# An attention and mixture-of-experts layer on eight cores: preparation products behind the keys, exponentials turned and copied half by half, a shorter key shift, GpSimd's subtraction behind the shifts

## The chip, the cores and the metric

The kernel runs on the 8 cores of one Trainium2 chip. No core talks to another: each computes 512 tokens of one of four sequences, and for the sums over a sequence reads the other 512 tokens too. The metric is device time in microseconds, from the start of the program to the end of its slowest core. A core has these engines: TensorE (PE in the profile, PEld its weight loads), VectorE (DVE), ScalarE (ACT), GpSimd (POOL) and SyncE (SP), which here only issues DMAs. Each runs its own list of instructions in order and waits on semaphores for the others.

## The reference, cut to what matters

```python
# x: (4, 1024, 256); 16 heads of 16 channels
def attention(x):                                 # applied to layernorm(x), added to x
    q, k, v = x @ Wq.T + bq, x @ Wk.T + bk, x @ Wv.T + bv    # split into heads
    q = softmax(q, axis=-1)                       # over the 16 channels of a head
    k = softmax(k, axis=-2)                       # over the 1024 tokens
    state = einsum('bhnd,bhne->bhde', k, v)       # 16 x 16 per head
    out = einsum('bhnd,bhde->bhne', q, state)     # heads joined again
    out = (out - mean(out)) * rsqrt(var(out) + eps) * ln_g + ln_b
    return out @ Wo.T + bo

def ffn(x):                                       # applied to layernorm(x), added to x
    # 16 experts, 4 picked per token by a gate over groups, each relu(x @ up.T)**2 @ down.T,
    # weighed, plus a shared one of the same kind, four times as wide
    ...
```

## The kernel before, in words

Every engine's program is written out by hand, in one function per engine; the order of the calls at the end of each is the order of its instructions. Nothing is scheduled by a tool, and all order between engines comes from the semaphores in the code.

Precision: a product of float32 numbers is made of three faster ones. Each operand is split into a high part, a rounded copy, and a low part, what is left over. For the weights ACT makes the high part (`f_split_hi`, L623) and GpSimd the low one (`f_split_lo`, L1068). There are 20 chunks of feed-forward weights, 4 shared and 16 experts; SP loads two chunks at a time into one of four slots, and may load into a slot again once GpSimd has split both chunks in it. Chunks 0 to 7 are split ahead of the feed-forward loop, the others in it.

The stages of a core, in order:

- Layer norm of x, transposes on PE (L292), then keys in two halves of 512 tokens (`key`, L302) for both blocks of 128 channels (KC = 2, index c), and queries (`query`, L331).
- Key maxima. DVE takes the maximum of each channel over both halves (`key_top`, L804); `key_shift` makes of the two maxima and the bias the shift for the exponential (L808, L809, L810). Between them DVE adds the bias to the queries and takes their maxima per head (L814, L820).
- Exponentials of the keys on ACT (`k_exponent`, L607): for each block of channels two halves, each with its sum.
- `e_turn` (L366) transposes them on PE, eight 128 by 128 blocks for each block of channels; ACT copies the first half to SBUF and DVE the second (`e_out`, L612 and L852).
- `prepare_wo` (L354, L356): the preparation products, four instructions each, from which DVE centres the output weights (L834) and makes a constant row (L836). They read the output weights scaled by ACT and a small tile made by GpSimd, and the row that comes of them is added to x by GpSimd (L1099).
- `x_by_e` (L374): normalized x times the exponentials, over tokens. There is a block for each half of the tokens and each block of channels, 16 instructions each. `state_sum` (L385) then multiplies by the value weights, and DVE scales the result, masks it by head and adds the value bias (L846, L848). Ahead of these, DVE makes the low parts of the centred output weights (L1016) and of the gate's weights (L1019), and the reciprocals of the exponentials' sums (L840, L841).
- The queries' softmax: GpSimd subtracts the maxima (L1094, one instruction for each half), ACT takes the exponential (L702), DVE the sums and reciprocals (L826, L828), GpSimd multiplies (L1103, two instructions). `q_turn` (L397) transposes them on PE.
- Attention (L403, L412), its layer norm, the output product, the second layer norm, the gate and routing on DVE, and the feed-forward loop, in which PE goes from product to product (L479 up, L521 down). DVE's `ln_var` (L763, L766) and `ln_norm` (L773 to L781) belong to the layer norms, with the roots on ACT (`ln_root`).

PE's order between the keys and the attention is written so:

```python
            query(1)
            key(1)
            e_turn(0)
            prepare_wo()
            x_by_e(0, 0)
            e_turn(1)
            x_by_e(0, 1)
            x_by_e(1, 0)
            q_turn()
```

Of the kernel before, what the change touches and what calls it, by code (L numbers as in the profile page):

```python
# [16 lines left out]
ALU = mybir.AluOpType  # L17
# [27 lines left out]
def layer_kernel(nc, x, weights, rows, columns, identity, masks, out):  # L45
# [16 lines left out]
    with ExitStack() as ctx:  # L62
# [218 lines left out]
        def _(pe):  # L281
# [25 lines left out]
            def key(h):  # L307
                pe.wait_ge(k_w_hi, 1)
                if h == 0:

                    for c in range(KC):
                        key_pass(h, c, w_hi, xT_hi)
                    pe.wait_ge(k_w_lo, 1)
                    for c in range(KC):
                        key_pass(h, c, w_lo, xT_hi)
                    for c in range(KC):
                        key_pass(h, c, w_hi, xT_lo)
                else:
                    for c in range(KC):
                        key_pass(h, c, w_hi, xT_hi)  # L320
                        key_pass(h, c, w_lo, xT_hi)
                        key_pass(h, c, w_hi, xT_lo)
# [24 lines left out]
            def prepare_wo():  # L347

                pe.wait_ge(ones_set, 1)
                pe.wait_ge(gain_done, KC)  # L350
                pe.wait_ge(bias_done, KC)
                pe.wait_ge(xT_lo_done, 2 * KC)
                for k in range(KC):
                    pe.matmul(bank[:, PREP_BANK, 0:C], ones_c[:], o_gain[:, k, :], start=k == 0, stop=k == KC - 1)  # L354
                for k in range(KC):
                    mm = pe.matmul(bank[:, PREP_BANK, C:2 * C], o_bias[:, k, :], raw_o[:, k, :],  # L356
                                   start=k == 0, stop=k == KC - 1)
                mm.then_inc(prep_full, 1)

            def e_turn(c):  # L360
                for j in range(HALVES):

                    pe.wait_ge(e_done, c * HALVES + HALVES)
                    for t in range(OWN):
                        at = j * TOK + t * P
                        mm = pe.transpose(bank[:, E_BANK[c][j], t * P:(t + 1) * P], e_chan[:, c, at:at + P], ident)  # L366
                    mm.then_inc(eT_full, 1)
# [166 lines left out]
            x_turn(1)  # L534
            query(1)
            key(1)
            e_turn(0)
            prepare_wo()
            x_by_e(0, 0)
            e_turn(1)  # L540
            x_by_e(0, 1)
# [41 lines left out]
        def _(act):  # L583
# [20 lines left out]
            def k_exponent(c):  # L604
                act.wait_ge(k_shift, c + 1)
                for h in range(HALVES):
                    a.activation(e_chan[:, c, h * TOK:(h + 1) * TOK], bank[:, K_BANK[h][c], :], ACT.Exp,  # L607
                                 bias=k_top[:, c, 3:4], accum_out=k_sum[:, c, h:h + 1]).then_inc(e_done, 1)
# [87 lines left out]
            f_split_hi(1)  # L696
            f_split_hi(2)
            k_exponent(0)
            k_exponent(1)
            e_out(0)  # L700
            act.wait_ge(q_less, 2)
            a.activation(q_tok[:], q_tok[:], ACT.Exp).then_inc(q_exp, 1)  # L702

            act.wait_ge(centred, KC)
            a.activation(w_hi[:, O_W:O_W + PIECE], o_gain[:].rearrange("p k c -> p (k c)"), ACT.Copy).then_inc(
                o_w_hi, 1)
            e_out(1)
            xe_copy(0)
            f_split_hi(3)
            f_split_hi(4)  # L710
            for c in range(KC):
                act.wait_ge(qT_full, c + 1)
                a.activation(q_chan[:, c, :], bank[:, QT_BANK[c], :], ACT.Copy).then_inc(qT_out, 1)
            xe_copy(1)
            f_split_hi(5)
            for c in range(KC):
                act.wait_ge(oT_full, c + 1)
                a.activation(o_hi[:, c, :], bank[:, OT_BANK[c], :], ACT.Copy).then_inc(oT_hi, 1)
            ln_root("o0")
            f_split_hi(6)  # L720
            ln_root("o1")
            f_split_hi(7)
            ln_root("f0")
            f_apply(0)
            f_high(0)
# [20 lines left out]
        def _(dve):  # L746
# [8 lines left out]
            def then(instruction):  # L755

                done(instruction)
                dve.wait_ge(dve_step, steps[0])
# [46 lines left out]

            def key_shift(c):

                then(v.tensor_tensor(k_top[:, c, 2:3], k_top[:, c, 0:1], k_top[:, c, 1:2], ALU.max))  # L808
                then(v.tensor_tensor(k_top[:, c, 2:3], k_top[:, c, 2:3], b_k[:, c:c + 1], ALU.add))  # L809
                v.tensor_tensor(k_top[:, c, 3:4], b_k[:, c:c + 1], k_top[:, c, 2:3], ALU.subtract).then_inc(k_shift, 1)  # L810

            def q_bias(j):
# [244 lines left out]
        @block.gpsimd  # L1057
        def _(pool):
            g = nc.gpsimd

            def split_lo(name_hi, at, raw, done):
                pool.wait_ge(name_hi, 1)
                g.tensor_tensor(w_lo[:, at:at + PIECE], raw, w_hi[:, at:at + PIECE].bitcast(F32),
                                ALU.subtract).then_inc(done, 1)

            def f_split_lo(j):
                pool.wait_ge(f_w_hi, j + 1)
                g.tensor_tensor(w_lo[:, f_columns(j)], f_raw(j), w_hi[:, f_columns(j)].bitcast(F32),  # L1068
                                ALU.subtract).then_inc(f_w_lo, 1)

            def heads(j):
                return q_tok[:, 2 * j:2 * j + 2, :].rearrange("p t (h d) -> p (t h) d", d=HEAD)

            def of_heads(buffer, j):
                n = 2 * HEADS
                return buffer[:, j * n:(j + 1) * n].unsqueeze(2).broadcast_to([P, n, HEAD])

            pool.wait_ge(xn_dve, 3)
            split_lo(k_w_hi, K_W, raw_k[:], k_w_lo)
            split_lo(q_w_hi, Q_W, raw_q[:], q_w_lo)  # L1080
            pool.wait_ge(columns_in, 16)
            pool.wait_ge(rows_in, 16)
            pool.wait_ge(ones_set, 1)
            for k in range(KC):

                g.tensor_scalar(o_bias[:, k, :], ones_c[:], ln_b[:, k:k + 1], float(C), ALU.mult,
                                ALU.mult).then_inc(bias_done, 1)
            pool.wait_ge(mask_in, 16)
            for c in range(KC):
                g.tensor_tensor(bv_heads[:, c, :], same_head, b_v[:, c * P:(c + 1) * P], ALU.mult).then_inc(bv_done, 1)  # L1090
            f_split_lo(0)
            for j in range(2):
                pool.wait_ge(q_top_done, j + 1)
                g.tensor_tensor(heads(j), heads(j), of_heads(q_top, j), ALU.subtract).then_inc(q_less, 1)  # L1094
                if j == 0:
                    pool.wait_ge(k_shift, KC)
                f_split_lo(j + 1)
            pool.wait_ge(row_done, 1)
            g.tensor_tensor(x_const, x_tok[:, 0:OWN, :], o_row[:].unsqueeze(1).broadcast_to([P, OWN, C]),  # L1099
                            ALU.add).then_inc(const_done, 1)  # L1100
            pool.wait_ge(q_sum_done, 1)
            for j in range(2):
                g.tensor_tensor(heads(j), heads(j), of_heads(q_sum[:, 1, :], j), ALU.mult).then_inc(q_soft, 1)  # L1103
            for j in range(3, CH):
                f_split_lo(j)


# [53 lines left out]
```

## Time and profile before

| what | us |
| --- | --- |
| median of 3 timed runs | 119.68 (118.43 to 119.7) |
| the profiled execution, whole | 118.57 |
| its span, slowest core (core 3) | 116.8 |
| spans of all cores | 113.8 to 116.8 |
| PE busy on core 3 | 105.5 |
| DVE busy | 82.1 |
| ACT busy | 50.5 |
| GpSimd busy | 36.8 |

The span runs from a core's first instruction to its last; what the profiled execution takes beyond it lies ahead of and behind the span. The profile shows one execution. Busy times are sums over stages with different limits, so the table tells how full each engine is, not which one a stage waits for. Matmuls overlap, so that two that stand in one row may take less than the sum of their times. The clock that TensorE was granted is a share of full speed.

### The profile page before, as it was taken

What the parts mean: (1) busy time and instruction counts of PE and PEld (TensorE: products, weight loads), DVE (VectorE), ACT (ScalarE), POOL (GpSimd) and SP (SyncE); (2) the same over time, 40 slices, a digit from 0 to 9 for tenths busy, and PEclk for the clock granted to TensorE, in tenths of its full rate; (3) what the DMA queues carried; (4) which work ended last, traced back from release to release, by engine and by line L of the source; (5) the groups of instructions that cost most, each with busy time, mean ns of one, the idle gap of its engine ahead of it and who ended that gap; (6) DMA issues with size and microseconds to landing.
All of it is one profiled execution on the core that took longest, in us unless ns stands there. A gap on an engine that the chain in (4) does not pass through costs nothing.

```text
span 116.8 us, 1697 instructions; the slowest of 8 cores (113.8 to 116.8 us)
## 1 busy us (share of the span) xinstructions
PE 105.5 (90%) x588; PEld 89.7 (77%) x588; DVE 82.1 (70%) x204; ACT 50.5 (43%) x104; POOL 36.8 (32%) x35
## 2 busy tenths in 40 slices
PE   6987999299999799599996999999999999999990
PEld 6974788188998479489984978888888888888860
DVE  0489999964994789982499375679966777777531
ACT  4145259482265253153495957153643322222200
POOL 0004724491995413300000176354744530000000
PEclk9999999958999999999999999999999999999998
DMA  2999994023004250140000029989509100000004
GB/s 92 171 263 277 306 347 181 0 36 143 0 0 130 65 173 0 28 152 0 0 6 0 11 48 126 281 232 358 222 0 314 45 0 0 0 0 6 0 0 180
DMA packets 4072, 12.24 MB, mean 105 GB/s; under 512 B 592, under 2 KB 848, under 8 KB 3680
## 3 DMA queue, kind: packets, MB, share of 16 engines
q1 hardware_dynamic: 3920, 12.06, 35.1%
q8 instruction: 5, 0.08, 0.3%
q10 hardware_dynamic: 144, 0.07, 0.2%
q14 instruction: 3, 0.02, 0.1%
HBM read 11.57 MB, written 0.56 MB: 104 GB/s over the span
## 4 chain that ended last, share of the span: by engine, by line
PE 62%; DVE 26%; DMA 4%; ACT 3%; issue 2%; SPq 0%
PE bank L521 23%; PE bank L479 19%; PE bank L374 6%; DMA x_tok<-x 4%; PE bank L366 2%; DVE xT_lo L799 2%; DVE root L773 2%; DVE xn L785 2%; DVE stats L792 2%; PE bank L444 2%; DVE k_top L804 2%; PE bank L470 2%; DVE x_tok L873 2%; PE bank L354 1%; ACT e_chan L607 1%
## 5 line engine op out<-in xcount | busy, mean ns | idle before, releaser
L1068 POOL TENSOR_TENSOR w_lo<-raw_f,w_hi 128x512 fp32r<-128x512 f32 x20 | 26.1, 1308 | 44.2 <-ACT w_hi L623 42.4
L654 ACT ACTIVATE xT_hi<-bank 128x512 fp32r<-128x512 f32 x20 | 12.0, 599 | 25.3 <-DVE bank L967 23.7
L974 DVE TENSOR_TENSOR xT_lo<-bank,xT_hi 128x512 fp32r<-128x512 f32 x20 | 13.6, 682 | 2.7 <-ACT xT_hi L654 2.6
L479 PE MATMUL bank<-f_hi,w_hi 128*128 128x512 f32 (+1 forms) x46 | 13.3, 370 | 0.0
L479 PE MATMUL bank<-f_hi,w_lo 128*128 128x512 f32 (+1 forms) x46 | 12.9, 362 | 0.0
L479 PE MATMUL bank<-f_lo,w_hi 128*128 128x512 f32 (+1 forms) x46 | 12.9, 362 | 0.0
L521 PE MATMUL bank<-xT_hi,w_hi 128*128 128x512 f32 x40 | 12.6, 392 | 0.0
L521 PE MATMUL bank<-xT_hi,w_lo 128*128 128x512 f32 x40 | 12.5, 389 | 0.0
L521 PE MATMUL bank<-xT_lo,w_hi 128*128 128x512 f32 x40 | 12.5, 389 | 0.0
L623 ACT ACTIVATE w_hi<-raw_f 128x512 fp32r<-128x512 f32 x20 | 12.1, 622 | 0.0
L967 DVE SCALAR_TENSOR_TENSOR bank<-bank,e_chan 128x512 f32<-128x512 f32 x16 | 11.2, 699 | 0.5
L285 PE MATMUL bank<-ones_c 128*128 128x128 f32 x66 | 10.6, 332 | 1.1 <-DVE eps_c L978 1.1
L285 PEld LDWEIGHTS bank<-ones_c 128*128 128x128 f32 x66 | 10.2, 246 | 1.1 <-DVE eps_c L978 1.1
L479 PEld LDWEIGHTS bank<-f_lo,w_hi 128*128 128x128 f32 x46 | 8.2, 188 | 1.4
L479 PEld LDWEIGHTS bank<-f_hi,w_lo 128*128 128x128 f32 x46 | 8.2, 188 | 1.3
L963 DVE SCALAR_TENSOR_TENSOR e_chan<-bank,xn 128x512 f32<-128x512 f32 x8 | 5.5, 687 | 4.9 <-PE bank L479 2.8
L479 PEld LDWEIGHTS bank<-f_hi,w_hi 128*128 128x128 f32 x46 | 8.0, 189 | 1.1
L521 PEld LDWEIGHTS bank<-xT_hi,w_hi 128*128 128x128 f32 x40 | 7.4, 188 | 1.7 <-ACT xn L671 0.3
L521 PEld LDWEIGHTS bank<-xT_hi,w_lo 128*128 128x128 f32 x40 | 7.5, 188 | 1.6
L521 PEld LDWEIGHTS bank<-xT_lo,w_hi 128*128 128x128 f32 x40 | 7.5, 188 | 1.6
L963 DVE SCALAR_TENSOR_TENSOR e_chan<-bank,e_tok 128x512 f32<-128x512 f32 x8 | 5.5, 689 | 4.2 <-PE bank L479 3.4
L374 PE MATMUL bank<-e_tok,xn 128*128 128x128 f32 x64 | 7.6, 275 | 0.0
(141 smaller groups left out, 170.4 us busy)
## 6 DMA issues: line engine op xcount, KB each, us to landing
raw_f<-weights SPq DMA_DIRECT2D x10, 512.0 KB, 8.6
e_tok<-g_dram SPq DMA_DIRECT2D x2, 1024.0 KB, 8.2
x_tok<-x SPq DMA_DIRECT2D x4, 256.0 KB, 5.7
xn<-g_dram SPq DMA_DIRECT2D x1, 1024.0 KB, 8.7
xn<-g_dram SPq DMA_DIRECT2D x1, 512.0 KB, 6.3
out<-x_tok SPq DMA_DIRECT2D x2, 256.0 KB, 2.1
row_c<-rows SPq DMA_DIRECT2D x1, 392.0 KB, 8.3
raw_k<-weights SPq DMA_DIRECT2D x1, 256.0 KB, 6.3
```

What stands on the lines that cost most here:

```text
L285: pe.matmul(bank[:, at, 0:P], ones_c[:], ones_c[:], start=True, stop=True)
L366: mm = pe.transpose(bank[:, E_BANK[c][j], t * P:(t + 1) * P], e_chan[:, c, at:at + P], ident)
L374: mm = pe.matmul(bank[:, XE_BANK[c][k], c * P:(c + 1) * P], xn[:, t, k * P:(k + 1) * P], e_tok[:, t, c * P:(c + 1) * P], start=t == 0, sto ...
L444: mm = pe.matmul(bank[:, GATE_BANK, t * 2 * E:(t + 1) * 2 * E], part[:, k, t * P:(t + 1) * P], gate_parts[:, k].rearrange("p n e -> p (n e)"),
L479: mm = pe.matmul(bank[:, HID_BANKS[j % len(HID_BANKS)], tokens], w[:, at:at + P], a[:, k, tokens], start=n == 0, stop=n == 3 * KC - 1)
L521: mm = pe.matmul(bank[:, DOWN_BANKS[c], :], w[:, col:col + P], part[:, j % HB, :], start=j == 0 and n == 0, stop=j == CH - 1 and n == 2)
L623: a.activation(w_hi[:, f_columns(j)], f_raw(j), ACT.Copy).then_inc(f_w_hi, 1)
L654: a.activation(y_hi[:, j % HB, :], y, ACT.Copy).then_inc(y_hi_done, 1)
L963: v.scalar_tensor_tensor(out=u[:, j % HB, :], in0=hid, scalar=0.0, in1=g_of(e), op0=ALU.max, op1=ALU.mult).then_inc(weighed, 1)
L967: v.scalar_tensor_tensor(out=bank[:, Y_BANKS[j % YR], :], in0=hid, scalar=0.0, in1=u[:, j % HB, :], op0=ALU.max, op1=ALU.mult).then_inc(ro ...
L974: v.tensor_tensor(y_lo[:, j % HB, :], bank[:, Y_BANKS[j % YR], :], y_hi[:, j % HB, :].bitcast(F32), ALU.subtract).then_inc(y_lo_done, 1)
L1068: g.tensor_tensor(w_lo[:, f_columns(j)], f_raw(j), w_hi[:, f_columns(j)].bitcast(F32), ALU.subtract).then_inc(f_w_lo, 1)
```

## The change

On PE `prepare_wo` goes ahead of `e_turn(0)`, and `e_turn` waits for the exponentials of the half that it transposes, no longer for both. On ACT the copy of the first half's transposes goes between the two blocks' exponentials, and the weight splits of chunks 3 to 7 each move one place up. DVE's `key_shift` takes the larger maximum and adds the bias in one instruction with two scalar operands. GpSimd waits for both key shifts ahead of its first subtraction, does both subtractions in a row, the queries' multiplication ahead of the sum of x and the constant row, and waits for both states ahead of the split of chunk 6.

```diff
             def e_turn(c):
                 for j in range(HALVES):
-                    pe.wait_ge(e_done, c * HALVES + HALVES)
+                    pe.wait_ge(e_done, c * HALVES + j + 1)
...
             key(1)
+            prepare_wo()
             e_turn(0)
-            prepare_wo()
             x_by_e(0, 0)
...
             k_exponent(0)
+            e_out(0)
             k_exponent(1)
-            e_out(0)
             act.wait_ge(q_less, 2)
             a.activation(q_tok[:], q_tok[:], ACT.Exp).then_inc(q_exp, 1)
+            f_split_hi(3)
...
             xe_copy(0)
-            f_split_hi(3)
             f_split_hi(4)
+            f_split_hi(5)
...
             xe_copy(1)
-            f_split_hi(5)
+            f_split_hi(6)
...
             ln_root("o0")
-            f_split_hi(6)
+            f_split_hi(7)
             ln_root("o1")
-            f_split_hi(7)
             ln_root("f0")
...
             def key_shift(c):
-                then(v.tensor_tensor(k_top[:, c, 2:3], k_top[:, c, 0:1], k_top[:, c, 1:2], ALU.max))
-                then(v.tensor_tensor(k_top[:, c, 2:3], k_top[:, c, 2:3], b_k[:, c:c + 1], ALU.add))
+                then(v.tensor_scalar(k_top[:, c, 2:3], k_top[:, c, 0:1], k_top[:, c, 1:2], b_k[:, c:c + 1], ALU.max,
+                                     ALU.add))
...
             f_split_lo(0)
+            pool.wait_ge(k_shift, KC)
             for j in range(2):
                 pool.wait_ge(q_top_done, j + 1)
                 g.tensor_tensor(heads(j), heads(j), of_heads(q_top, j), ALU.subtract).then_inc(q_less, 1)
-                if j == 0:
-                    pool.wait_ge(k_shift, KC)
-                f_split_lo(j + 1)
-            pool.wait_ge(row_done, 1)
-            g.tensor_tensor(x_const, x_tok[:, 0:OWN, :], o_row[:].unsqueeze(1).broadcast_to([P, OWN, C]),
-                            ALU.add).then_inc(const_done, 1)
+            for j in (1, 2):
+                f_split_lo(j)
             pool.wait_ge(q_sum_done, 1)
             for j in range(2):
                 g.tensor_tensor(heads(j), heads(j), of_heads(q_sum[:, 1, :], j), ALU.mult).then_inc(q_soft, 1)
+            pool.wait_ge(row_done, 1)
+            g.tensor_tensor(x_const, x_tok[:, 0:OWN, :], o_row[:].unsqueeze(1).broadcast_to([P, OWN, C]),
+                            ALU.add).then_inc(const_done, 1)
             for j in range(3, CH):
+                if j == 6:
+                    pool.wait_ge(state_done, KC)
                 f_split_lo(j)
```

How the instructions stand on an engine, with - for the kernel before and + for the changed one. First PE, from the last key products to the second block's transposes:

```order
 L302 MATMUL bank<-xT_hi,w_lo 128x512 x2
 L302 MATMUL bank<-xT_lo,w_hi 128x512 x2
-L366 MATMUL bank<-ident_c,e_chan 128x128 x8
 L354 MATMUL bank<-o_gain,ones_c 128x256 x2
 L356 MATMUL bank<-raw_o,o_bias 128x256 x2
+L366 MATMUL bank<-ident_c,e_chan 128x128 x8
 L374 MATMUL bank<-e_tok,xn 128x128 x8
 L366 MATMUL bank<-ident_c,e_chan 128x128 x8
```

The preparation products now follow the key products directly, and the transposes of the first block's exponentials follow them.

ACT, from the first weight splits to the copy of the second block's transposes; line numbers of the changed kernel are one or two higher:

```order
 L623 ACTIVATE w_hi<-raw_f 128x512 x3
-L607 ACTIVATE e_chan,k_sum<-bank,k_top 128x512 x4
+L607 ACTIVATE e_chan,k_sum<-bank,k_top 128x512 x2
 L612 ACTIVATE e_tok<-bank 128x4x128
+L607 ACTIVATE e_chan,k_sum<-bank,k_top 128x512 x2
 L702 ACTIVATE q_tok<-q_tok 128x1024
-L705 ACTIVATE w_hi<-o_gain 128x512
+L623 ACTIVATE w_hi<-raw_f 128x512
+L706 ACTIVATE w_hi<-o_gain 128x512
 L612 ACTIVATE e_tok<-bank 128x4x128
```

The copy of the first transposes has moved between the exponentials, and a weight split stands behind the queries' exponential.

GpSimd, from the first chunk's split to the last one's; L1094 and L1095 subtract the maxima, L1103 and L1100 multiply, L1099 and L1102 make the sum of x and the row:

```order
 L1068 TENSOR_TENSOR w_lo<-raw_f,w_hi 128x512
-L1094 TENSOR_TENSOR q_tok<-q_tok,q_top 128x512
-L1068 TENSOR_TENSOR w_lo<-raw_f,w_hi 128x512
-L1094 TENSOR_TENSOR q_tok<-q_tok,q_top 128x512
-L1068 TENSOR_TENSOR w_lo<-raw_f,w_hi 128x512
-L1099 TENSOR_TENSOR x_tok<-x_tok,o_row 128x1024
-L1103 TENSOR_TENSOR q_tok<-q_tok,q_sum 128x512 x2
+L1095 TENSOR_TENSOR q_tok<-q_tok,q_top 128x512 x2
+L1068 TENSOR_TENSOR w_lo<-raw_f,w_hi 128x512 x2
+L1100 TENSOR_TENSOR q_tok<-q_tok,q_sum 128x512 x2
+L1102 TENSOR_TENSOR x_tok<-x_tok,o_row 128x1024
 L1068 TENSOR_TENSOR w_lo<-raw_f,w_hi 128x512 x17
```

The subtractions, the splits of chunks 1 and 2 and the multiplications each stand together now, and the sum is behind the multiplications.

## Rows read from the trace of the kernel before

**Rows 1.** View of the cores: span and mean granted TensorE clock

```profile
core 3: 116.8 us, clock 0.981
core 4: 116.2 us, clock 0.985
```

**Rows 2.** Chain that ended last, core 3: start us, us, what

```profile
20.61 0.95 DVE k_top L808
...
21.98 1.46 ACT e_chan L607 x4
...
25.38 1.71 PE bank L354 x4
...
27.98 1.78 PE bank L374 x16
...
34.21 0.87 PE bank L397 x8
...
35.53 1.58 PE bank L374 x14
```

**Rows 3.** Timeline, PE, core 3, keys' end: start us, us, instruction [idle before]

```profile
20.59 0.61 PE L302 MATMUL bank<-xT_lo,w_hi 128*128 128x512 f32 x2
23.48 1.90 PE L366 MATMUL bank<-ident_c,e_chan 128*128 128x128 f32 x8 [2.27 <-ACT e_chan L607]
```

**Rows 4.** Windows, core 3: stretch, busy us by engine (PE, PEld, DVE, ACT, POOL), granted clock

```profile
24.00:28.00 4.00, 4.00 (x17) 3.52 (x16) 1.15 (x2) 2.31 (x6) 2.76 (x3) 0.62 0.43 131
```

**Rows 5.** Chain that ended last, core 4

```profile
24.61 1.10 PE bank L366 x8
25.71 0.86 PE bank L354 x4
...
38.05 1.06 DVE state L848
```

**Rows 6.** Timeline, PE, core 4, last key products

```profile
21.74 0.61 PE L302 MATMUL bank<-xT_lo,w_hi 128*128 128x512 f32 x2
```

**Rows 7.** Timeline, ACT, core 3, exponentials and the copy

```profile
21.98 0.69 ACT L607 ACTIVATE e_chan<-bank,k_top 128x512 f32<-128x512 f32 x1 [1.79 <-DVE k_top L810]
...
24.65 0.61 ACT L612 ACTIVATE e_tok<-bank 128x512 f32<-128x512 f32 x1
25.62 1.06 ACT L702 ACTIVATE q_tok<-q_tok 128x1024 f32<-128x1024 f32 x1 [0.37 <-POOL q_tok L1094]
```

**Rows 8.** Timeline, DVE, core 3

```profile
21.79 0.16 DVE L810 TENSOR_TENSOR k_top<-col_c,k_top 128x1 f32<-128x1 f32 x1
...
29.02 1.21 DVE L826 TENSOR_REDUCE q_sum<-q_tok 128x64 f32<-128x1024 f32 x1
30.26 0.55 DVE L828 RECIPROCAL q_sum<-q_sum 128x64 f32<-128x64 f32 x1
30.73 0.85 DVE L840 TENSOR_TENSOR k_sum<-k_sum 128x1 f32<-128x1 f32 x1
...
38.59 1.04 DVE L848 TENSOR_TENSOR state<-state,bv_heads 128x128 f32<-128x128 f32 x1
...
47.39 0.48 DVE L766 TENSOR_SCALAR root<-mv 128x2 f32<-128x2 f32 x1
```

**Rows 9.** Timeline, GpSimd (POOL), core 3

```profile
20.47 1.07 POOL L1094 TENSOR_TENSOR q_tok<-q_tok,q_top 128x512 f32<-128x512 f32 x1
...
29.18 2.38 POOL L1099 TENSOR_TENSOR x_tok<-x_tok,o_row 128x1024 f32<-128x1024 f32 x1 [2.37 <-DVE o_row L836]
31.52 2.07 POOL L1103 TENSOR_TENSOR q_tok<-q_tok,q_sum 128x512 f32<-128x512 f32 x2
...
38.23 1.26 POOL L1068 TENSOR_TENSOR w_lo<-raw_f,w_hi 128x512 fp32r<-128x512 f32 x1 [1.71 <-ACT w_hi L623]
...
46.57 1.27 POOL L1068 TENSOR_TENSOR w_lo<-raw_f,w_hi 128x512 fp32r<-128x512 f32 x1 [1.85 <-ACT w_hi L623]
```

**Rows 10.** Page, costliest groups: instructions | busy, mean ns | idle before

```profile
L623 ACT ACTIVATE w_hi<-raw_f 128x512 fp32r<-128x512 f32 x20 | 12.1, 622 | 0.0
```

More of the change, by code:

```diff
@@ L1094, in _ @@
                 g.tensor_tensor(heads(j), heads(j), of_heads(q_top, j), ALU.subtract).then_inc(q_less, 1)
-                if j == 0:
-                    pool.wait_ge(k_shift, KC)
-                f_split_lo(j + 1)
+            for j in (1, 2):
+                f_split_lo(j)
+            pool.wait_ge(q_sum_done, 1)
+            for j in range(2):
+                g.tensor_tensor(heads(j), heads(j), of_heads(q_sum[:, 1, :], j), ALU.mult).then_inc(q_soft, 1)
             pool.wait_ge(row_done, 1)
@@ L1100, in _ @@
                             ALU.add).then_inc(const_done, 1)
-            pool.wait_ge(q_sum_done, 1)
-            for j in range(2):
-                g.tensor_tensor(heads(j), heads(j), of_heads(q_sum[:, 1, :], j), ALU.mult).then_inc(q_soft, 1)
             for j in range(3, CH):
+                if j == 6:
+                    pool.wait_ge(state_done, KC)
                 f_split_lo(j)
```

## The prediction

> **What bounds the kernel now.** I read the spans of the cores first [rows 1]. The program ends with its slowest core: core 3 at 116.8 us, core 4 at 116.2 us. The profiled execution took 118.57 us, so 1.77 us lie around the span. My sum is made against 118.57; the median of the three timed runs, 119.68, lies 1.1 us above it.
>
> Next the chain that ended last, from the keys to the attention [rows 2]. It leaves the key maxima on DVE (L804, L808, L809, L810), goes over the exponentials on ACT (L607), and from 23.48 us it is PE: transposes of the exponentials (L366), the preparation products (L354, L356), x by e (L374), the queries' transposes (L397), and again x by e. What the reader should see is that PE has nothing to do between its last key product and the first transposes: the product pair that starts at 20.59 us is over at 21.20, the transposes start at 23.48 after 2.27 us of idleness [rows 3]. The preparation products need none of the exponentials, and stand behind that gap.
>
> Second, the clock. In 24 to 28 us core 3 was granted 0.62 of full speed, a mixture of TensorE's two levels, 1.2 and 2.4 GHz [rows 4]. Eight transposes took 1.90 us there [rows 3] and four preparation products 1.71 us [rows 2]; on core 4 the same took 1.10 and 0.86 us [rows 5]. So the fall costs core 3 (1.90 - 1.10) + (1.71 - 0.86) = 1.65 us. Core 4 had the same idle gap and kept its clock, but came later: its last key pair starts at 21.74 us against 20.59 [rows 6]. That is why both end within 0.6 us.
>
> Third, everything behind the attention is a fixed length: L848, the last step of the second state, ends on core 3 at 38.59 + 1.04 = 39.63 us [rows 8], 77.2 us ahead of that core's end, and on core 4 at 38.05 + 1.06 = 39.11 us [rows 5], 77.1 us ahead of its end. What the change gains up to that point arrives at the end, if nothing in the tail depends on the clock time.
>
> **The change part by part**, in core 3's times.
>
> Key shift and GpSimd's subtraction. L808 took 0.95 us, from 20.61 to 21.56 [rows 2], while GpSimd's L1094 ran from 20.47 to 21.54 [rows 9]; L810, the same kind of operation with GpSimd idle, takes 0.16 us [rows 8]. GpSimd now waits for both shifts, so the merged operation should take 0.16 and the next 0.16, with about 0.02 between. The shift is ready near 20.98 instead of 21.95: 0.97 earlier, of which some 0.78 is the hold and 0.19 the operation saved. The exponentials start at 21.0. The two halves take 1.46 us together [rows 2], so they end near 21.75 and 22.45. What GpSimd's wait holds back is its subtraction for the first half of the queries, by 1.9 us; but the exponential of the queries (L702) needs both, and the second cannot start before the second maximum, which DVE takes behind both shifts.
>
> The Trainium skill (SBUF — State Buffer, Who interferes with whom) says that a VectorE operation with two SBUF inputs, and a tensor_scalar in a two-port mode, is shut out for the whole of a GpSimd instruction that started first. The trace agrees: L766, a tensor_scalar, took 0.48 us beside GpSimd's L1068 at 46.57 [rows 8, 9]. By that rule the merged operation is no safer than the old one: only GpSimd's wait protects it, and with a GpSimd instruction at its side the hold of 0.78 us would be back: 116.7 us in place of the sum below.
>
> Preparation products behind the keys. They are two groups of four, 0.86 us each at the high level (L354 in [rows 5]; L356 has the same count and shape), 1.72 us. They start when the keys are done, near 21.1, and end at 22.8. Their inputs are there: ACT, which makes one, had idled 1.79 us ahead of L607 [rows 7], and GpSimd, which makes the other, had gone on to L1094 at 20.47 [rows 9]. The transposes of exponentials (0.87 us for eight, as L397 [rows 2]) follow from 22.8 to 23.7, with both halves' exponentials ready. PE's gap is closed, so I take the clock as high throughout.
>
> Half by half. ACT's copy of the first half (0.61 us [rows 7]) now stands between the two channels' exponentials. Half the transposes are there at 22.8 + 0.44 plus some 0.2 of tail = 23.45, so the copy ends near 24.1, and the first x by e starts at 24.1. ACT idles 1.0 us ahead of the copy, and the second channel's exponentials end at 24.05 + 1.46 = 25.5 rather than by 24.65, where the copy used to start [rows 7]. PE asks for them only at 24.1 + 1.78 = 25.9 (the first block's 1.78 [rows 2]), so this delay costs nothing; if that cover were gone, it would cost the 0.85 us. Then come transposes 0.87 and two blocks of x by e, 2 x 1.78: PE is at the queries' transposes at 30.35. Before it was there at 34.21 [rows 2].
>
> The queries. Their exponential follows at 25.5 and takes 1.06 [rows 7]: 26.55. DVE's sums and reciprocals take 1.21 + 0.55 [rows 8]: 28.35. GpSimd multiplies for 2.07 [rows 9]: 30.45. GpSimd used to do the 2.38 us of L1099 ahead of that; now it stands behind. So L397 waits about 0.15 us on PE: 30.5 to 31.37. With this margin nearly at nothing, any delay of the query chain counts fully. The first state's sum takes 0.45 (35.53 less the end of L397, 34.21 + 0.87), the last x by e starts at 31.8. Before, L374 began at 35.53 [rows 2] and L848 at 38.59, 3.06 later, so L848 could start near 34.9.
>
> GpSimd beside the states. L848 took 1.04 us because L1068 ran from 38.23 to 39.49 [rows 8, 9]. Now GpSimd runs without pause from 28.4: 2.07, then 2.38, then splits of 1.27 until its new wait for both states. DVE's operations with two SBUF inputs fall into that run, the split of the output weights (L1016), L1019 and both L848. Unhindered, L848 would end at 35.05; if each is passed one GpSimd instruction later, at about 36.2; with one split more, 37.4. I take 36.2, a hold as long as before (1.04) plus what the first state waits, because every such row of before shows a hold. So core 3 gains 39.63 - 36.2 = 3.4 us, and core 4, which had no fall to lose, 3.4 - 1.65 = 1.75 us.
>
> The weight splits moved on ACT and GpSimd. ACT's split that stood between the second attention root and the first feed-forward root is gone. With it goes the L1068 at 46.57 that held L766 for 0.48 where L810 took 0.16: a further 0.3 us. The split behind the first attention root stays, as its neighbour takes its place, and so does what it holds. SP's loads wait for GpSimd's splits: the fifth is issued 1 to 2 us later (an estimate: the second split now stands behind one more subtraction of 1.07 us and its wait for the second maximum), the later ones sooner. ACT's splits waited 0.0 us in all for loads [rows 10], so I cost this at nothing; a late load would stop the split of the ninth chunk, which lies in the loop after the routing.
>
> Sum: core 3 gains 3.4 + 0.3 = 3.7 and ends at 113.1; core 4 gains 1.75 + 0.3 = 2.05 and ends at 114.15. Core 4 becomes the slowest. With 1.77 around it: **115.9 us**. The gain of the kernel against its own profile is smaller than core 3's because the core that started late takes over. In a run where the late core also falls in clock before, its old time is 116.2 + 1.65 + 1.77 = 119.6 us, which is what two of the three timed runs show; after, it would be 115.9 too.
>
> Unknown costs: the hold at the states from -1.1 to +1.2 us; the slowest core's start, since a run whose cores all start like core 3 ends at 113.1 where I have 114.15, about 1.1 us less. That gives 114.4 to 117.1 for this case; both below together reach 113.7, and I take only a part of that in.
>
> **The rivals.**
>
> GpSimd's run shuts DVE out. If GpSimd's next instruction always took the port ahead of a waiting DVE operation, DVE would be let in only when GpSimd stops at its wait for the states: 30.45 + 2.38 + 3 x 1.27 = 36.6, then L1019 and two pairs of L846 and L848, about 1.2 (an estimate): 37.8, and up to 38.2 if L1016 comes between; 1.6 to 2 us later than I take. Time 117.7 us. Against it: L840 ended at 30.73 + 0.85 = 31.58 [rows 8], just as GpSimd passed from L1099 (to 31.56) to L1103 (from 31.52) [rows 9], so a waiting operation is let in between. The wait ahead of the split of chunk 6 bounds this rival.
>
> The clock falls anyway. Core 4 kept its clock over the same gap that core 3 lost it after, so the gap alone does not decide. If the fall belongs to what PE did earlier, it comes on the preparation products; they head a serial chain, so the 1.65 us come fully: 117.55 us. The Trainium skill (TensorE: Matmul & The Clock Gate, What's actually happening) says that the gate follows how busy PE has been lately, which speaks for my case; core 4's row shows that a gap need not bring it down.
>
> Slower than before: the low level stays. On core 3 it ended inside an unbroken run of products. The new order has short waits on PE, at 23.7 (0.4 us) and at 30.4. If PE fell and did not come back until the queries' transposes, the 8.8 us of products from 21.1 to 30.35 would take twice as long: up to 8.8 - 0.5 = 8.3 us more, 124.2 us. It decides from the point where products worth 2.7 us run at the low level (118.57 less my sum), and 3.9 us for 1% slower. No stretch of before shows that much, and the gap is gone.
>
> **Chances.** Forecast 0.72, GpSimd's run 0.11, clock 0.13, low level 0.04. The range takes the first three in: 114.2 to 117.9. A change of less than about 1% cannot be told from none here, 1.2 us. The first case is faster by over 1%; the two middle ones are 0.7 to 0.9% below the profile, though 1.7% or more below the median, and I count half of them as no change. Faster 0.84, same 0.12, slower 0.04.
>
> **What would show it.** L808 near 0.16 us; the exponentials about 1 us earlier against the last key product; L354 directly behind L302 with no idle ahead; granted clock 1.00 in 20 to 28 us on all cores; the first x by e 2.9 us behind the last key product's end, where it was 6.8; PE's wait ahead of L397 under 0.5 us; L766 at the feed-forward root near 0.17; L848 still held; the tail 0.3 shorter. I am wrong if PE waits long at L397 or for the states, or if a core still shows the low level after the keys.

## The result and the profile after

The changed kernel takes 115.44 us in the median of four runs (115.32 to 115.65), the kernel before, over four runs too, 119.37 us (118.43 to 119.7): a ratio of 0.9675, 95% interval 0.9609 to 0.9741. The profiled execution took 115.32 us, with a span of 113.4 us; 1.92 us lie around it. In some executions, with either kernel, the time was longer, up to 127.42 us, mostly with a lower clock on the cores of one die; the medians and ratios below leave these out.

The slowest core is now core 5. These are its spans beside two others, from the view of the cores:

```profile
core 1: 113.0 us, clock 0.985
...
core 5: 113.4 us, clock 0.985
core 6: 111.1 us, clock 1.000
```

PE's timeline of core 5, from the last key products to the queries' transposes, and the second state's sum (start us, us, instruction, and in brackets idle time ahead and who ended it):

```profile
21.49 0.62 PE L302 MATMUL bank<-xT_lo,w_hi 128*128 128x512 f32 x2
21.95 1.03 PE L354 MATMUL bank<-o_gain,ones_c 128*128 128x256 f32 x4
22.81 1.03 PE L356 MATMUL bank<-raw_o,o_bias 128*128 128x256 f32 x4
23.68 1.04 PE L366 MATMUL bank<-ident_c,e_chan 128*128 128x128 f32 x8
24.96 2.05 PE L374 MATMUL bank<-e_tok,xn 128*128 128x128 f32 x16 [0.25 <-ACT e_tok L612]
26.85 1.04 PE L366 MATMUL bank<-ident_c,e_chan 128*128 128x128 f32 x8
27.73 3.74 PE L374 MATMUL bank<-e_tok,xn 128*128 128x128 f32 x32
31.30 1.04 PE L397 MATMUL bank<-ident_c,q_tok 128*128 128x128 f32 x8
...
34.71 0.71 PE L385 MATMUL bank<-raw_v,xe 128*128 128x128 f32 x4
```

The 2.27 us of idleness of [rows 3] are gone; the only gap left up to L397 is 0.25 us, ahead of the first x by e. It starts 2.85 us behind the end of the last key product (22.11), where before it was 4.92 to 4.94 us on cores that kept their clock, and 6.4 to 6.6 where the clock fell. In the windows of this core the granted clock is now 1.00 where [rows 4] had 0.62:

```profile
21.00:24.00 3.00, 3.00 (x16) 2.54 (x15) 2.65 (x8) 1.53 (x5) 0.99 (x2) 1.00 0.00 0
24.00:28.00 4.00, 3.75 (x34) 3.51 (x33) 3.12 (x6) 3.69 (x8) 3.73 (x4) 1.00 0.00 0
```

It is 1.00 there on all eight cores; before, four of the eight (2, 3, 6, 7) had lost it. DVE's timeline of the same core: the merged key shift, the operations beside GpSimd, and L766 at the first feed-forward root, which answers to the last of [rows 8]:

```profile
21.51 0.27 DVE L808 TENSOR_SCALAR k_top<-k_top,col_c 128x1 f32<-128x1 f32 x1
21.82 0.16 DVE L810 TENSOR_TENSOR k_top<-col_c,k_top 128x1 f32<-128x1 f32 x1
...
31.03 0.70 DVE L1016 TENSOR_TENSOR w_lo<-o_gain,w_hi 128x512 fp32r<-128x512 f32 x1
31.66 2.34 DVE L1019 TENSOR_TENSOR gate_parts<-col_c,gate_parts 128x32 fp32r<-128x32 f32 x1
...
34.30 1.03 DVE L848 TENSOR_TENSOR state<-state,bv_heads 128x128 f32<-128x128 f32 x1
35.46 0.35 DVE L846 SCALAR_TENSOR_TENSOR state<-bank,k_sum,mask_c 128x128 f32<-128x128 f32 x1
35.85 0.75 DVE L848 TENSOR_TENSOR state<-state,bv_heads 128x128 f32<-128x128 f32 x1
...
44.35 0.17 DVE L766 TENSOR_SCALAR root<-mv 128x2 f32<-128x2 f32 x1
```

And GpSimd's, for [rows 9]:

```profile
29.12 2.07 POOL L1100 TENSOR_TENSOR q_tok<-q_tok,q_sum 128x512 f32<-128x512 f32 x2 [0.82 <-DVE q_sum L828]
31.15 2.81 POOL L1102 TENSOR_TENSOR x_tok<-x_tok,o_row 128x1024 f32<-128x1024 f32 x1
33.91 5.04 POOL L1068 TENSOR_TENSOR w_lo<-raw_f,w_hi 128x512 fp32r<-128x512 f32 x4
```

GpSimd runs without pause from 29.12 to 38.95 us, and DVE's operations with two SBUF inputs fall into it: L1019 is held until L1102 ends, each L848 until the split beside it ends. The last of the four splits, that of chunk 6, starts near 37.7 us (33.91 and three splits of 1.26), when both states have been done since 36.60: GpSimd's new wait ahead of it held nothing in this kernel. It did hold that split, by 0.23 us, in the variants below with the products back and without halves, and by 0.84 with the row first.

Because cores reach the end of their keys at different times, the best measure in what follows is the stretch **from the keys to the states**: from the end of the last L302 to the end of the second L848. It agrees between the cores of a run to some hundredths. Before it was 16.75 us on cores 0, 1, 4 and 5 and 18.4 to 18.5 us on the four that fell in clock; now it is 14.50 on all eight. For the slowest cores: core 3 before, 21.20 + 18.43 + 77.17 = 116.8; core 5 after, 22.11 + 14.49 + 76.80 = 113.4. So 3.9 us went between the keys and the states and 0.4 behind them, and 0.9 came back because the core that is last now ends its keys later.

### The profile page after: what moved, and what is told of

Read it like the earlier page. It is cut to its first block, busy times and chain, and to the rows that moved or that the text cites. A ratio compares the mean times of both kernels' runs of the same rounds, so it can differ in the third digit from the quotient of the medians.

```text
span 113.4 us, 1696 instructions; the slowest of 8 cores (111.1 to 113.4 us)
## 1 busy us (share of the span) xinstructions
PE 104.0 (92%) x588; PEld 88.8 (78%) x588; DVE 81.3 (72%) x202; ACT 50.3 (44%) x104; POOL 36.8 (32%) x35
## 4 chain that ended last, share of the span: by engine, by line
PE 73%; DVE 16%; DMA 4%; ACT 3%; issue 2%
PE bank L521 23%; PE bank L479 20%; PE bank L302 7%; PE bank L374 6%; DMA x_tok<-x 4%; PE bank L331 3%; PE bank L444 2%; PE bank L470 2%; DVE x_tok L873 2%; PE bank L292 1%; DVE stats L792 1%; DVE x_tok L1055 1%; PE bank L366 1%; PE bank L431 1%; PE bank L385 1%
## 5 line engine op out<-in xcount | busy, mean ns | idle before, releaser
L285 PE MATMUL bank<-ones_c 128*128 128x128 f32 x66 | 9.7, 312 | 1.1 <-DVE eps_c L978 1.1
L285 PEld LDWEIGHTS bank<-ones_c 128*128 128x128 f32 x66 | 9.3, 227 | 1.1 <-DVE eps_c L978 1.1
```

The lines of the kernel that those rows point to most:

```text
L285: pe.matmul(bank[:, at, 0:P], ones_c[:], ones_c[:], start=True, stop=True)
```

## The experiments

Every kernel was profiled, and timed beside the kernel before on the same chip; there were several such groups, and times compare within a group, ratios across them. The table gives the ratio of their times with its 95% interval, and from the trace the start of the first x by e behind the keys and the stretch from the keys to the states.

| kernel | ratio to before | x by e, us | keys to states, us |
| --- | --- | --- | --- |
| before | 1 | 4.9 (6.4 to 6.6) | 16.75 (18.4 to 18.5) |
| changed | 0.9675 (0.9609 to 0.9741) | 2.86 | 14.50 |
| products moved, alone | 0.9789 (0.9717 to 0.9861) | 4.1 | 16.01 |
| key shift and subtraction, alone | 0.9845 (0.9772 to 0.9919) | 4.07 | 16.22 |
| changed, products back | 0.9734 (0.9672 to 0.9797) | 3.64 | 15.44 |
| changed, key shift back | 0.9711 (0.9632 to 0.9789) | 2.93 | 14.87 |
| changed, no halves | 0.9821 (0.9739 to 0.9902) | 3.25 | 15.44 |
| changed, row first | 0.9814 (0.9726 to 0.9902) | 2.86 | 15.47 |
| before, filler in the gap | 0.9882 (0.9785 to 0.9979) | 4.93 | 16.75 |

**Products moved, alone.**

```diff
# the kernel before
+            prepare_wo()
             e_turn(0)
-            prepare_wo()
```

> The kernel before with the preparation products ahead of the first transposes, nothing else. I count from the end of the last key product to the end of the second L848: 16.76 us before on a core that kept its clock, 18.43 where it fell, 14.50 in the changed kernel. Theory A (the gain is that PE has work in the gap, with or without the products alone; each part closes a piece of it): the gap falls from 2.27 to about 0.65 us, but the first copy still stands behind four exponentials, so the first x by e starts about 4.1 us behind the keys instead of 2.9: 15.6 to 15.9 us, no fall of the clock behind the keys, time near 117.2. Theory B (moving the products is the change, the rest is trimming): near the changed kernel, 14.5 to 15.0, time 115.4 to 116.

16.01 us on seven cores (16.2 on the eighth), no core low behind the keys, median 116.31 us. Theory B is refuted: the products alone give 0.74 of the 2.25 us that the whole change gives on a core that kept its clock. PE waits for both halves of the exponentials, then for the copy that stands behind all of them, as PE's timeline of core 1 shows:

```profile
20.38 1.03 PE L354 MATMUL bank<-o_gain,ones_c 128*128 128x256 f32 x4
21.25 1.03 PE L356 MATMUL bank<-raw_o,o_bias 128*128 128x256 f32 x4
22.80 1.09 PE L366 MATMUL bank<-ident_c,e_chan 128*128 128x128 f32 x8 [0.53 <-ACT e_chan L607]
24.62 2.05 PE L374 MATMUL bank<-e_tok,xn 128*128 128x128 f32 x16 [0.73 <-ACT e_tok L612]
```

**Changed, with the products back.**

```diff
# the changed kernel
-            prepare_wo()
             e_turn(0)
+            prepare_wo()
```

> The changed kernel with the preparation products put back behind the first transposes. Theory A: earlier exponentials and the wait by halves close most of the gap by themselves; transposes start about 0.7 us behind the keys, the first x by e 0.7 us later than in the changed kernel: 15.2 us from the keys to the states, no fall of the clock, time near 116.1. Theory B: the gap of about 2 us is back, the clock falls on some cores, time above 117.4.

No fall of the clock on any core, and the gap that is left is 0.74 us, here on core 0:

```profile
21.16 1.32 PE L366 MATMUL bank<-ident_c,e_chan 128*128 128x128 f32 x8 [0.74 <-ACT e_chan L607]
```

The first x by e is 0.78 us later, as theory A has it, and the states 0.94, 0.24 more than expected: the second L848 met an earlier part of a split, had more of it to wait for, and took 1.02 us. Median 115.61 us. So the moved products are not needed to close most of the gap; moved alone, they left 0.53 and 0.73 us of it.

**Changed, with the key shift back**, in three operations, and GpSimd's subtraction beside it.

```diff
# the changed kernel
-                then(v.tensor_scalar(... ALU.max, ALU.add))
+                then(v.tensor_tensor(... ALU.max))
+                then(v.tensor_tensor(... ALU.add))
...
-            pool.wait_ge(k_shift, KC)
             for j in range(2):
                 pool.wait_ge(q_top_done, j + 1)
                 g.tensor_tensor(heads(j), heads(j), of_heads(q_top, j), ALU.subtract).then_inc(q_less, 1)
-            for j in (1, 2):
-                f_split_lo(j)
+                if j == 0:
+                    pool.wait_ge(k_shift, KC)
+                f_split_lo(j + 1)
```

> The changed kernel with the key shift in three operations and GpSimd's first subtraction beside it, as before. The exponentials start 0.87 us later. Theory A: the preparation products cover that, and it comes back only through the queries' chain, whose multiplication ends about 0.45 us later while PE's margin there is 0.1: 14.8 to 15.0 us from the keys to the states, time near 115.8. Rival: the exponentials are on the path and the whole 0.87 comes back: 15.4 us, time 116.3.

14.87 us. The first x by e moves by 0.07 us only, from 2.86 to 2.93; most of the rest of the 0.37 comes in ahead of the queries' transposes, which start 0.32 us later because GpSimd's multiplication ends later, as theory A says. The products cover the shift. Median 115.41 us, so against the changed kernel the time alone tells nothing.

**Key shift and subtraction, alone**: the same edit the other way, in the kernel before.

> The kernel before with the merged key shift and GpSimd's subtraction behind the shifts, nothing else. The gap falls from 2.27 to about 1.4 us. Theory A: the 0.87 us come in full, since here the exponentials are on the path: 15.8 to 15.9 us where the clock is kept; if the length of the idle time sets the fall, no core falls and the time is near 117.2; if what came before it does, some cores still fall, with 17.5 us from the keys to the states, and the time is near 118.5.

No core fell: with 1.41 us without work, all eight kept the high level behind the keys, where with 2.27 us four did not. The x by e is earlier by the full 0.87 us (4.07 against 4.94). But the states gain 0.53 and not 0.87: on core 1, PE is through with x by e near 31.3, and GpSimd's multiplication, still behind the sum with the row, ends at 31.51. Median 117.04 us.

```profile
27.13 2.36 POOL L1099 TENSOR_TENSOR x_tok<-x_tok,o_row 128x1024 f32<-128x1024 f32 x1
29.45 2.06 POOL L1103 TENSOR_TENSOR q_tok<-q_tok,q_sum 128x512 f32<-128x512 f32 x2
```

**Changed, without the halves.**

```diff
# the changed kernel
-                    pe.wait_ge(e_done, c * HALVES + j + 1)
+                    pe.wait_ge(e_done, c * HALVES + HALVES)
...
             k_exponent(0)
-            e_out(0)
             k_exponent(1)
+            e_out(0)
```

> The changed kernel with the transposes waiting for both halves and the first copy behind all four exponentials, as before. Theory A: the wait for both halves costs nothing, as PE is in the preparation products until 1.7 us behind the keys; the copy is 0.6 us later and so is the first x by e: 15.1 us from the keys to the states, time near 116.0. Rival: the second block's exponentials and the queries' exponential come 1.4 us earlier and their chain pays this back: 14.5 us, time near 115.4.

The first x by e is 0.40 us later, not 0.6, yet the states come 0.94 later: the second L848 falls on the start of a split and takes 1.30 us instead of 0.75. That longer hold is more than half of the 0.94. The rival's payback is not there. Median 116.13 us.

**Changed, with the row first on GpSimd.**

```diff
# the changed kernel
+            pool.wait_ge(row_done, 1)
+            g.tensor_tensor(x_const, ...)
             pool.wait_ge(q_sum_done, 1)
             for j in range(2):
                 g.tensor_tensor(heads(j), heads(j), of_heads(q_sum[:, 1, :], j), ALU.mult)...
-            pool.wait_ge(row_done, 1)
-            g.tensor_tensor(x_const, ...)
```

> The changed kernel with GpSimd's sum of x and the constant row ahead of the queries' multiplication, as before. By my margin (PE was ready for the queries' transposes 0.1 us behind GpSimd's multiplication) the sum, 2.4 us, ends about 1.5 us behind the point where the multiplication started, so PE waits about 1.4 us: 15.9 us from the keys to the states, less what the state's hold gives back, time near 116.6. Rival: PE has slack there and nothing changes.

PE waits, here on core 3, where the changed kernel had no wait:

```profile
31.96 1.09 PE L397 MATMUL bank<-ident_c,q_tok 128*128 128x128 f32 x8 [1.22 <-POOL q_tok L1103]
```

The states come 0.97 us later, since L848, now clear of a split, gives back some (0.29 us for 0.75). Median 116.10 us. Without GpSimd's new order the other parts would have lost 1.2 us at this wait.

**Before, with a filler in the gap**, to see the clock by itself.

```diff
# the kernel before
             key(1)
+            warm(8, PREP_BANK)
             e_turn(0)
```

> The kernel before with 8 warm-up products (16 instructions, about 1.75 us) between the last key product and the first transposes, nothing moved; their result is not used. It closes PE's gap of 2.27 us to about 0.5 without moving any work. If the idle time brings the fall: no core falls, 16.75 us from the keys to the states on all cores, the time 0 to 1.65 us below before, near 117.5. If what came before it does, some cores still fall, 18.4 us there, and the time is that of before.

PE's timeline of core 1; L285 is the filler:

```profile
20.62 0.62 PE L302 MATMUL bank<-xT_lo,w_hi 128*128 128x512 f32 x2
21.09 1.95 PE L285 MATMUL bank<-ones_c 128*128 128x128 f32 x16
23.51 1.09 PE L366 MATMUL bank<-ident_c,e_chan 128*128 128x128 f32 x8 [0.47 <-ACT e_chan L608]
```

16.75 us on every core, none low behind the keys, median 117.82 us beside 119.13 of before on that chip. With the idle time filled and the work at its old times, the fall is gone, and keeping the clock alone is worth 1.2% (0.2 to 2.2). The other executions fit: with the filler, in four executions, 5 of 32 cores had a mean clock of 0.985 or less over the span, in six of the kernel before on that chip 27 of 48. Why the same 2.27 us took four cores of before to the low level and left four is not shown.

**GpSimd's wait for the states two splits earlier**, and **a longer warm-up**, each in the changed kernel.

```diff
-                if j == 6:
+                if j == 4:
                     pool.wait_ge(state_done, KC)
```

> The changed kernel with GpSimd's wait for both states ahead of the split of chunk 4 instead of chunk 6. The second L848 took 0.75 us beside a split; without one 0.16. Theory A: 13.9 us from the keys to the states, the end 0.6 us earlier, time near 114.8. Rival: the splits that are pushed back hold DVE's operations in the layer norm behind the attention, and the 0.6 is paid back: 115.4.

```diff
-            warm(18, 7)
+            warm(24, 7)
```

> The changed kernel with 24 warm-up products at the start instead of 18. The slowest cores (1 and 5) showed the low clock level in 10 to 14 us, behind 1.4 to 1.5 us without work ahead of the first transposes, and took 4.8 us for the first keys where others took 3.2. Theory A: 1.3 us more warm-up closes that idle time; the slowest core loses the fall (1.6 us) and early cores start up to 1.3 us later: time near 114.4. Rival: the warm-up only delays every core: 116.5.

The first: 14.03 us from the keys to the states, L848 at 0.29 us, median 114.64, ratio 0.9679 (0.9612 to 0.9746). Part is paid back: the splits, pushed back, now hold L766 ahead of the first attention root. On core 0:

```profile
34.88 0.29 DVE L848 TENSOR_TENSOR state<-state,bv_heads 128x128 f32<-128x128 f32 x1
...
37.95 1.07 DVE L766 TENSOR_SCALAR root<-mv 128x2 f32<-128x2 f32 x1
```

so that 0.47 us at the states have become 0.27 at the second residual (L873 at 22.64 us behind the keys, where the changed kernel has 22.91). The second: 14.50 us as before, no core low ahead of the keys, median 114.48, ratio 0.9670 (0.9597 to 0.9743). On its chip the kernel before was faster too (118.14 us), and the ratios of both are that of the changed kernel; whether they are faster, these two runs don't tell.

**Both steps together**, beside **the changed kernel again** on one chip, five rounds each.

> The changed kernel with 24 warm-up products and GpSimd's wait for the states ahead of the split of chunk 4, on the chip on which the changed kernel runs again. Theory A: both steps add up, as they lie in different stages: 14.03 us from the keys to the states, no low clock level ahead of or behind the keys, time 0.7 to 1.2 us below the changed kernel. Rival: the longer warm-up delays the early cores to where the late ones were, and nothing is left.

> The changed kernel once more, so that it shares the chip with the version that takes both steps. 14.50 us from the keys to the states; ratio to before 0.967 within its interval of 0.961 to 0.974; median near 115.2.

Both: 114.65 us, ratio 0.9651 (0.9570 to 0.9731), 14.03 us from the keys to the states, no core low in the profiled execution. The changed kernel: 115.30 us, 0.9697 (0.9634 to 0.9760), 14.50 us. The 0.65 us lie just below the 0.7 to 1.2 that I expected, and the intervals overlap.

**The split of chunk 7 put back.**

```diff
# the changed kernel
-            f_split_hi(7)
             ln_root("o1")
+            f_split_hi(7)
             ln_root("f0")
```

> The changed kernel with the split of chunk 7 put back behind the second attention root. By my step, L766 ahead of the first feed-forward root takes 0.48 us again and the end is 0.3 us later. The hold behind the first attention root, L773's 0.90, goes, so 0.75 us are won there: net 0.4 us earlier. Rival: the split lands elsewhere on the path and the net is nothing or a loss.

Median 114.65 us, ratio 0.9631 (0.9540 to 0.9723); keys to states 14.50. DVE's timeline of core 0 shows L773 free, and L766 held as it was before:

```profile
39.09 0.16 DVE L773 TENSOR_TENSOR root<-root 128x2 f32<-128x2 f32 x1
...
41.90 0.49 DVE L766 TENSOR_SCALAR root<-mv 128x2 f32<-128x2 f32 x1
...
42.88 0.88 DVE L873 SCALAR_TENSOR_TENSOR x_tok<-bank,root,x_tok 128x256 f32<-128x256 f32 x2
```

In the changed kernel, core 0, the same L773 took 0.90 us, L766 0.17, and L873 started at 43.34:

```profile
39.13 0.90 DVE L773 TENSOR_TENSOR root<-root 128x2 f32<-128x2 f32 x1
...
42.68 0.17 DVE L766 TENSOR_SCALAR root<-mv 128x2 f32<-128x2 f32 x1
...
43.34 0.88 DVE L873 SCALAR_TENSOR_TENSOR x_tok<-bank,root,x_tok 128x256 f32<-128x256 f32 x2
```

From the end of the second L848 to that L873 it is 7.99 us here, 8.39 in the changed kernel and 8.72 in the kernel before: the net 0.4 us are there. The time alone does not show them: the interval of this ratio overlaps that of the changed kernel on the same chip. This is the version that I would take, with the two steps above; all three together were not run.

## Why the prediction was right, and where it was off

- Forecast: 115.9 us, range 114.2 to 117.9; measured 115.44. The sum for a core that kept its clock was 2.05 us; such cores gained 2.25 up to the states and 0.33 behind them, 2.6 us. The gain in the sum was too small by about 0.5, and it is one term, below. The profiled time, 115.32, lies 0.6 below the forecast: this 0.5 and two chances that partly cancel, the last core's keys ending at 22.11 where I had 22.35 and 1.92 us around the span where I had 1.77.
- Key shift, predicted 0.97 us earlier: 0.87. The start of L808 to the first exponential took 1.37 us before (20.61 to 21.98) and takes 0.50 (21.51 to 22.01). The hold is gone, but the merged operation takes 0.27 us, not the 0.16 of L810 that I put in; two rows of the same count of elements do not cost the same in another form.
- Gap and clock: no idle ahead of L354, 1.00 on all cores. The filler shows that the fall needs the idle time, and that it was worth 1.6 to 1.8 us on each core that had it: 18.38 to 18.53 us became 16.75. I had 1.65. My rival that the fall would come anyway is refuted by both profiled executions of the changed kernel, and so is the one that the level stays low.
- The price of the key shift's hold: I wrote that with a GpSimd instruction at its side the 0.78 us would be back in full, 116.7 us. With the shift put back, the exponentials start 0.87 us later and the states come 0.37 later: behind the moved products the exponentials had slack, and mostly the queries' chain paid.
- First x by e, predicted 2.9 us behind the keys: 2.85. The delay of the second block's exponentials cost nothing, as I had it: no idle ahead of the second L366.
- The queries, predicted wait 0.15 us: none. GpSimd's multiplication ended at 29.12 + 2.07 = 31.19, and PE came at 31.30. The margin of 0.1 is real: with the row first PE waits 1.22 us.
- The step that was mis-sized is the hold at the states. I put the second L848's end at 36.2 in core 3's times, 15.0 us behind the keys; it is 14.50. I took a hold as long as before, 1.04 us, and added a wait for the first state. In fact what held L1019 and the first L848 cost nothing: they were done at 35.33, and PE gave the second L846 its input only at 35.42. The second L848 then lost only what was left of the split that was running: 0.75 us, where 0.29 is what it takes in the clear (I had 0.16, from L810). Unhindered I had 35.05 - 21.2 = 13.85; the early wait shows 14.03.
- GpSimd shutting DVE out: refuted. L1019, both L848 and L840 each got in between two of GpSimd's instructions, though it had the next one ready.
- The tail, predicted 0.3 us shorter: 0.33 up to L873, from L766's 0.17. I took the hold behind the first attention root as given. The change carries it over, and it was worth more than the one that it removed.
- The Trainium skill (SBUF — State Buffer, Who interferes with whom) has the loser of the shared port wait until the other's instruction is over. The trace agrees: L1019, begun at 31.66 us beside L1102, took 2.34 us and ended at 34.00, L1102 at 33.96. The other direction fits less closely: L1102 took 2.81 us where L1099 took 2.38 [rows 9], 0.43 longer, and 0.58 us of L1016's 0.70 lay behind its start.
- Against its own profile the kernel gained 3.25 us, 118.57 to 115.32; against the median, 3.9. The late core was to take over, and one did: core 5 ends its keys at 22.11. It ends them 1.68 us behind core 0, in about equal parts because it starts them later (10.85 us against 9.96) and because it takes longer from the first to the last (11.26 us against 10.47): its first keys take 4.8 us against 3.2, at a low clock, as the windows show:

```profile
10.00:14.00 4.00, 3.66 (x13) 2.65 (x12) 3.90 (x13) 2.11 (x5) 2.46 (x3) 0.68 0.95 264
```

Core 4 of the kernel before had the low level there too, 0.63 in 10 to 12 us and 0.51 in 12 to 14, which I did not follow up.

**The parts do not add.** Alone, the products give 0.74 and the key shift 0.53 us; taken out of the whole, the products cost 0.94, the key shift 0.37, the halves 0.94, GpSimd's order 0.97. The products, the shift and the halves shorten one chain that goes PE, ACT, PE; GpSimd's order shortens the queries' chain that joins it at L397. Whichever part is missing leaves a wait at one of these places, and moves the second L848 against GpSimd's splits: 0.27 of the products' 0.94 us and 0.55 of the halves' are its longer hold.

## What to carry to other kernels

Where an engine idles at a hand-over and work that needs nothing from it stands behind, move that work into the gap first, and then price the other parts against what is left of the gap, not against the gap as it was. On TensorE count the idle time twice: as time, and as what the clock may lose afterwards, on each core separately, since the slowest core decides. When GpSimd's work is moved, follow each VectorE operation with two SBUF inputs in the stretch that it is moved to: in these runs it lost what was left of the GpSimd instruction that was running, so that the instruction's start decides how much that is. A loss counts only where the operation is waited for: the 2.34 us of L1019 cost nothing.

## What the runs showed of the hardware that I had not expected

- A tensor_scalar on 128x1 with two scalar operands takes 0.27 us, a tensor_tensor on 128x1 0.16 us.
- The same 2.27 us without work behind the keys took four cores to the low level of 1.2 GHz and left four at 2.4 GHz; with 1.41, 0.74, 0.53, 0.47 us or none there, no core of any profiled execution went low behind the keys.
- Ahead of the keys it was otherwise: cores 1 and 5 of the changed kernel were at 0.60 and 0.68 of the clock in 10 to 14 us, behind 1.37 and 1.49 us without work ahead of the first transposes and two short waits. The length of that idle time does not decide by itself: core 1 of the kernel with GpSimd's wait two splits earlier fell after 1.03 us, core 1 of the one with the split put back kept its level after 1.78. With six more warm-up products no core showed the fall in either profiled execution; in one of the nine timed ones a core's mean clock was 0.985, as on cores 1 and 5 here, and where it fell is not known.
- Eight cores of the changed kernel, in a dense stretch of products, showed 1.00 in every window from 21 to 34 us.
